# Retention of a macaron block: next chunk's scores ahead of this chunk's outputs, state product last in the sum, new state behind all four decay products

**Profiler page.** The page is one execution under the profiler, slowest core; times in us unless marked ns, Lnnn a source line. Parts: engine busy times, 40 slices in busy tenths (PEclk is TensorE's granted clock), DMA queues, the critical chain, the costliest instruction groups (busy, mean ns, idle before and its releaser), DMA issues. The chain is left out here.

```text
span 1933.3 us, 30370 instructions
## 1 busy us (share of the span) xinstructions
PE 1676.1 (87%) x10673; PEld 952.5 (49%) x10673; DVE 1468.5 (76%) x2501; ACT 947.0 (49%) x1798; POOL 355.7 (18%) x698
## 2 busy tenths in 40 slices
PE   5899999789999999999998899999865588885565
PEld 5788888421111111111113688888744455553354
DVE  5755555889999999999973765557688768886886
ACT  3223324368888888888886323232344311112442
POOL 5310013540000010000003200100113232333111
PEclk9999999889999999999999999999888889997888
DMA  3000001120001100110100100000000000000000
GB/s 121 1 1 0 0 0 48 51 83 21 22 28 32 35 21 22 42 33 21 37 8 9 30 24 0 0 0 1 1 0 1 1 1 2 1 1 1 1 22 22
DMA packets 25296, 35.84 MB, mean 19 GB/s; under 512 B 5808, under 2 KB 19696, under 8 KB 24672
## 3 DMA queue, kind: packets, MB, share of 16 engines
q1 hardware_dynamic: 25184, 34.38, 5.9%
HBM read 22.57 MB, written 8.78 MB: 16 GB/s over the span
## 5 line engine op out<-in xcount | busy, mean ns | idle before, releaser
L1086 DVE TENSOR_REDUCE neg_half<-PS 128x2 f32<-128x1024 f32 x512 | 601.4, 1220 | 38.6 <-PE PS L928 23.6
L1023 ACT ACTIVATE probs<-PS 128x512 f32<-128x512 f32 x1024 | 528.9, 603 | 112.3 <-PE PS L939 112.2
L502 ACT ACTIVATE shared<-PS 128x512 f32<-128x512 f32 x256 | 152.6, 597 | 374.6 <-PE PS L411 362.6
L598 DVE TENSOR_TENSOR shared<-shared,PS 128x512 f32<-128x512 f32 x256 | 177.8, 718 | 155.9 <-ACT shared L502 154.1
L939 PE MATMUL PS<-qk_all 51*128 51x512 bf16 x1024 | 279.4, 387 | 17.0 <-ACT probs L1023 12.1
L951 PE MATMUL PS<-probs,Vg 128*32 128x512 f32 x2048 | 274.5, 608 | 0.1
L420 PEld LDWEIGHTS PS<-wd,shared 128*128 128x128 f32 x2048 | 249.0, 192 | 11.1 <-issue 0.5
L420 PE MATMUL PS<-wd,shared 128*128 128x128 f32 x2048 | 250.3, 276 | 0.0
L939 PEld LDWEIGHTS PS<-qk_all 51*128 51x128 bf16 x1024 | 71.7, 93 | 337.1 <-ACT probs L1023 318.6
L928 PE MATMUL PS<-qk_all 48*128 48x512 bf16 x1024 | 194.1, 391 | 17.5 <-DVE neg_half L1086 15.1
L606 DVE SCALAR_TENSOR_TENSOR x<-PS,gates,x 128x128 f32 (+1 forms) x512 | 146.8, 368 | 69.4 <-PE PS L420 69.4
(11 more groups left out here) (209 smaller groups left out, 2133.5 us busy)
## 6 DMA issues: line engine op xcount, KB each, us to landing
split<-qk_all SPq DMA_DIRECT2D x16, 384.0 KB, 3.3
qk_all<-split SPq DMA_DIRECT2D x64, 96.0 KB
qk_all<-split SPq DMA_DIRECT2D x64, 64.0 KB
qk_all<-split SPq DMA_DIRECT2D x64, 32.0 KB
shared<-OTs SPq DMA_DIRECT2D x60, 32.0 KB
probs<-in_ret_const SPq DMA_DIRECT2D x1, 1538.5 KB, 6.7
qk_all<-negT SPq DMA_DIRECT2D x96, 4.0 KB, 1.7
SC<-inverse SPq DMA_DIRECT2D x3, 512.0 KB, 5.1
```

The lines of the kernel that those rows point to most:

```text
L502: act.activation(sg[:, f, :], bank(f), ACT.Silu).then_inc(s["silu"], 1)
L598: dve.tensor_tensor(h[:, FCH * (e % 2) + f, :], sg[:, f, :], bank(2 + f), ALU.mult).then_inc(s["h"], 1)
L1023: act.activation(probs[:, n % 2, STRIPS * strip + pair, :], bank(RING_AT + use % RING), ACT.Exp, scale=ATT_SCALE).then_inc(s["exped"], 1)
L1086: dve.tensor_reduce(neg_half[m % 2][:, i % 2, :, at], bank(use_bank(i, m), 2).rearrange("p (s w) -> p s w", s=STRIPS), AX.X, ALU.max, nega ...
```

**Starting point.**

| | us |
|---|---|
| median of 3 runs | 1945.7 (1944.68 to 1946.38) |
| the profiled execution | 1935.43 |
| its span | 1933.3 |
| PE busy / DVE busy / ACT busy / POOL busy | 1676.1 / 1468.5 / 947.0 / 355.7 |
| first decay product to last output copy of retention | 1563.65 to 1753.81, 190.16 long |

**Reference program.**

```python
def _L1_attn_ref(x, Wq, Wk, Wv, gn_weight, gn_bias, Wout):   # B, L, D_MODEL = 4, 1024, 128; 16 heads of 8
    Q = jnp.einsum('bld,hde->bhle', x, Wq)
    K = jnp.einsum('bld,hde->bhle', x, Wk)
    V = jnp.einsum('bld,hde->bhle', x, Wv)
    Dm = _decay_mask(Lq)                     # gamma_h ** (l - m) where l >= m, else 0
    scores = jnp.einsum('bhle,bhme->bhlm', Q, K) * Dm[None] / math.sqrt(HEAD_DIM)
    out = jnp.einsum('bhlm,bhme->bhle', scores, V)
    ...                                      # mean and variance by head over all of L, scale, bias
    return combined @ Wout

x = x + 0.5 * _L0_ffn_ref(_layernorm(x), ...)     # mixture of experts
x = x + _L0_attn_ref(_layernorm(x), ...)
x = x + 0.5 * _L0_ffn_ref(_layernorm(x), ...)
x = x + 0.5 * _L1_ffn_ref(_layernorm(x), ...)     # fp4 quantised
x = x + _L1_attn_ref(_layernorm(x), ...)          # retention, the stage that is changed
x = x + 0.5 * _L1_ffn_ref(_layernorm(x), ...)
```

**Patch.** The projections run three chunks ahead (three buffers for queries, keys, values and their decayed forms), and the decay products get two buffers. TensorE issues the scores of chunk k+1, then the outputs of chunk k with the state product last, the state update of k, the projections of k+3 and the transpose of k+4. VectorE makes the four decay products of k, then the state from chunk k-1's update, then the masks of k+2 and the normalised tokens of k+5. The rolled loop over batches 1 and 2 is written out. The rest of the diff is the same work under new indices.

```diff
-        rxn, rxT, qd, kd = (carve(2 * P).rearrange("p (u w) -> p u w", u=2) for _ in range(4))
-        pj = carve(8 * P).rearrange("p (u w) -> p u w", u=2)
+        rxn, rxT = (carve(2 * P).rearrange("p (u w) -> p u w", u=2) for _ in range(2))
+        qd, kd = (carve(3 * P).rearrange("p (u w) -> p u w", u=3) for _ in range(2))
+        pj = carve(12 * P).rearrange("p (u w) -> p u w", u=3)
...
-        pd = shared[:, 0:HG * JH * P].rearrange("p (g j l) -> p g j l", g=HG, j=JH)
+        pd = shared[:, :].rearrange("p (u g j l) -> p u g j l", u=2, g=HG, j=JH)
...
+            def score(k):
+                pe.wait_ge(s["masked"], k + 1)
+                for g in range(HG):
+                    wait(pe, s["decayed"], HG * (k - 1) + g + 1)
+                    pe.matmul(bank(g), kT[g * 32:(g + 1) * 32, k % 3, :], qm[g * 32:(g + 1) * 32, k % 2, :, :],
+                              start=True, stop=True).then_inc(s["scoreT"], 1)
+
+            def outputs(k):
+                b, c = k // BT, k % BT
+                wait(pe, s["o"], k)
+                pe.wait_ge(s["vm"], k + 1)
+                pe.wait_ge(s["decayed"], HG * (k + 1))
+                for j in range(JH):
+                    for g in range(HG):
+                        last = pe.matmul(bank(6)[g * 32:(g + 1) * 32, 0:P], vm[:, k % 2, j, g * 32:(g + 1) * 32],
+                                         pd[:, k % 2, g, j, :], start=(j == 0), stop=(c == 0 and j == JH - 1),
+                                         skip_group_check=True)
+                if c > 0:
+                    pe.wait_ge(s["state"], b * STATES + c)
+                    last = pe.matmul(bank(6)[:, 0:P], state[:, :], qd[:, k % 3, :], start=False, stop=True, skip_group_check=True)
+                last.then_inc(s["o_ps"], 1)
 
             def average(b):
                 pe.wait_ge(s["moments"], b + 1)
                 return pe.matmul(bank(7)[:, 3 * P:3 * P + 2], k_avg, moments[:, :], start=True, stop=True)
 
+            def update(k):
+                b, c = k // BT, k % BT
+                if c == BT - 1:
+                    return
+                if c == 0:
+                    wait(pe, s["state"], b * STATES)
+                if b > 0 and c == 1:
+                    average(b - 1)
+                if b > 0 and c in Y_CHUNKS:
+                    pe.wait_ge(s["cn"], b)
+                    for j in range(2):
+                        t = 2 * (c - Y_CHUNKS[0]) + j
+                        pe.matmul(bank(7)[:, (1 + j) * P:(2 + j) * P], cn[:, t * P:(t + 1) * P], wout[:, :], start=True, stop=True)
+                pe.matmul(bank(7)[:, 0:P], kd[:, k % 3, :], vs[:, k % 3, :], start=True, stop=True).then_inc(s["update"], 1)
...
+            transposeT(0)
+            transposeT(1)
+            project(0)
+            project(1)
+            transposeT(2)
+            project(2)
+            transposeT(3)
+            score(0)
+            for k in range(CHUNKS_ALL):
+                if k + 1 < CHUNKS_ALL:
+                    score(k + 1)
+                outputs(k)
+                update(k)
+                if k + 3 < CHUNKS_ALL:
+                    project(k + 3)
+                if k + 4 < CHUNKS_ALL:
+                    transposeT(k + 4)
...
+            turned(0)
+            turned(1)
+            projected(0)
+            projected(1)
+            turned(2)
+            projected(2)
+            turned(3)
+            for k in range(CHUNKS_ALL):
+                b, c = k // BT, k % BT
+                act.wait_ge(s["o_ps"], k + 1)
+                act.activation(ro[:, outputs_of(b) + c * P:outputs_of(b) + (c + 1) * P], bank(6)[:, 0:P], ACT.Copy).then_inc(s["o"], 1)
+                if k + 3 < CHUNKS_ALL:
+                    projected(k + 3)
+                if k + 4 < CHUNKS_ALL:
+                    turned(k + 4)
...
+                    ln_finish(pool, 5, (b - 1) * 2)
+                if b > 1 and c == 0:
+                    ln_finish(pool, 5, (b - 2) * 2 + 1)
+            ln_finish(pool, 5, (BATCH - 2) * 2 + 1)
...
-                wait(dve, s["o_ps"], k - 1)
-                dve.tensor_tensor(qd[:, u, :], o[:, 0:P], k_qd, ALU.mult)
-                dve.tensor_tensor(kd[:, u, :], o[:, 2 * P:3 * P], k_kd, ALU.mult).then_inc(s["masked"], 1)
+                wait(dve, s["o_ps"], k - 2)
+                dve.tensor_tensor(qd[:, k % 3, :], o[:, 0:P], k_qd, ALU.mult)
+                dve.tensor_tensor(kd[:, k % 3, :], o[:, 2 * P:3 * P], k_kd, ALU.mult).then_inc(s["masked"], 1)
...
+            def decay(k, g):
+                dve.wait_ge(s["scoreT"], HG * k + g + 1)
+                dve.tensor_tensor(pd[:, k % 2, g, :, :].rearrange("p j l -> p (j l)"), bank(g), k_decay[:, g * GW:(g + 1) * GW],
+                                  ALU.mult).then_inc(s["decayed"], 1)
+            def new_state(k):
+                b, c = k // BT, k % BT
+                if c == BT - 1:
+                    return
+                dve.wait_ge(s["update"], b * STATES + c + 1)
+                if c == 0:
+                    dve.tensor_tensor(state[:, :], bank(7)[:, 0:P], k_blk, ALU.mult).then_inc(s["state"], 1)
+                    return
+                own(dve.tensor_tensor(rtmp[:, :], bank(7)[:, 0:P], k_blk, ALU.mult))
+                if b > 0 and c == 1:
+                    group_variance(b - 1)
+                if b > 0 and c in Y_CHUNKS:
+                    at = c - Y_CHUNKS[0]
+                    if at == 2:
+                        dve.wait_ge(s["added"], len(Y_CHUNKS) * (b - 1) + at)
+                    xs = x[:, (b - 1) * BT + 2 * at:(b - 1) * BT + 2 * at + 2, :].rearrange("p t c -> p (t c)")
+                    dve.tensor_tensor(xs, bank(7)[:, P:3 * P], xs, ALU.add).then_inc(s["added"], 1)
+                dve.wait_ge(s["o_ps"], k + 1)
+                dve.scalar_tensor_tensor(state[:, :], state[:, :], k_g128, rtmp[:, :], ALU.mult,
+                                         ALU.add).then_inc(s["state"], 1)
+                if b > 0 and c == Y_CHUNKS[2]:
+                    ln_stats(dve, (b - 1) * 2)
+
             dve.wait_ge(ld["ret"], 32)
+            norm(0)
+            norm(1)
+            norm(2)
+            masks(0)
+            norm(3)
+            masks(1)
+            norm(4)
+            for k in range(CHUNKS_ALL):
+                b, c = k // BT, k % BT
+                wait(dve, s["o_ps"], k - 1)
+                for g in range(HG):
+                    decay(k, g)
+                if k > 0:
+                    new_state(k - 1)
+                if b > 0 and c == 3:
+                    group_affine(b - 1)
+                if k + 2 < CHUNKS_ALL:
+                    masks(k + 2)
+                if b > 0 and c == 0:
+                    group_moments(b - 1)
+                if b > 0 and c == BT - 1:
+                    dve.wait_ge(s["added"], len(Y_CHUNKS) * b)
+                    ln_stats(dve, (b - 1) * 2 + 1)
+                if k + 5 < CHUNKS_ALL:
+                    norm(k + 5)
```

More of the change, by code:

```diff
@@ L1552, in macaron @@
         STATES = BT - 1
-        NORM_LINKS, STATE_LINKS = 9, BT - 2
         RET_ADDED = (BATCH - 1) * len(Y_CHUNKS) + 2
         CHUNKS_ALL = BATCH * BT
[L1557 to L1562, removed]
         def outputs_of(b):
@@ L1569, in ret_pe, with transposeT, project @@
             s = ret
-            def transposeT(k, u):
+            def transposeT(k):
                 pe.wait_ge(s["xn"], k + 1)
                 wait(pe, s["pj"], k - 1)
-                pe.transpose(bank(4 + u)[:, 0:P], rxn[:, u, :], ident[:, :]).then_inc(s["xT_ps"], 1)
-            def project(k, u):
+                pe.transpose(bank(4 + k % 2)[:, 0:P], rxn[:, k % 2, :], ident[:, :]).then_inc(s["xT_ps"], 1)
+            def project(k):
                 pe.wait_ge(s["xT"], k + 1)
[L1578 to L1581, removed]
+                o, xt = bank(4 + k % 2), rxT[:, k % 2, :]
+                pe.matmul(o[:, 0:P], wret[:, 0:C], xt, start=True, stop=True)
+                pe.matmul(o[:, P:2 * P], wret[:, C:2 * C], xt, start=True, stop=True)
+                pe.matmul(o[:, 2 * P:4 * P], xt, wret[:, C:3 * C], start=True, stop=True).then_inc(s["proj"], 1)
@@ L1585, in average @@
                 return pe.matmul(bank(7)[:, 3 * P:3 * P + 2], k_avg, moments[:, :], start=True, stop=True)
[L1587 to L1623, removed]
@@ L1625, in ret_pe @@
-            transposeT(0, 0)
-            project(0, 0)
-            batches(pe, batch)
+            def update(k):
[12 more added lines that the diff above has]
+                pe.matmul(bank(7)[:, 0:P], kd[:, k % 3, :], vs[:, k % 3, :], start=True, stop=True).then_inc(s["update"], 1)
@@ L1639, in ret_act, with turned, projected @@
             s = ret
-            def chunk_in(k, u):
+            def turned(k):
                 act.wait_ge(s["xT_ps"], k + 1)
-                act.activation(rxT[:, u, :], bank(4 + u)[:, 0:P], ACT.Copy).then_inc(s["xT"], 1)
+                act.activation(rxT[:, k % 2, :], bank(4 + k % 2)[:, 0:P], ACT.Copy).then_inc(s["xT"], 1)
```

(82 more changed lines are left out.)

**Estimate beforehand.** The prediction took VectorE's own work to bound retention's chunks. It summed 20 us of idle time back, plus 2 moved ahead, minus 3 at the start: 1945.7 - 19 = 1926.7, or 1927 us, range 1919 to 1937.

**After the run.** Run time went down by 0.87%.

| | before | after |
|---|---|---|
| median, us | 1945.7 (1944.68 to 1946.38, 5 runs) | 1928.25 (1923.99 to 1934.71, 5 runs) |
| profiled execution, us | 1935.43 | 1923.99 |
| its span, us | 1933.3 | 1922.2 |
| retention, first decay product to last output copy, us | 190.16 | 167.90 |

The ratio of after to before is 0.9913, with a 95% interval of 0.9893 to 0.9933: the change makes the kernel 17.45 us faster on the medians, 13 to 21 us by the interval. Stages that the change does not touch differ by up to 10 us between executions: the last sum that retention waits for begins at 1554.39 us in the profile before, at 1563.08 in the one after, and at 1564.82 in that of the kernel before with nothing but its rolled loop written out. So what happened inside retention is read from its own stretch.

What follows compares the result with a forecast made beforehand.

Steps and rivals of the forecast that it cites:

- VectorE's two waits on TensorE: In retention's chunks, VectorE waits 12.5 us for the state update and 9.0 us for scores; the change removes both.
- VectorE as the floor: In retention's chunks, no arithmetic is removed, so VectorE's own work, 163.97 of 190.16 us, sets the floor.
- small stops: Inside retention, 6 us of VectorE's 26.2 us idle time was left as new small stops, an estimate; 20 come back.
- 2 us of work in front of the loop: One more chunk's masks and three more normalised chunks move ahead of the loop, about 2 us.
- the longer start: Before the first score, two more projections and transposes with their copies were estimated to cost 3 us more.
- The stops of the rolled loop: Stops of 3.8 us, twice, and 4.2 us should shrink with values made earlier and the rolled loop written out.
- two stops of the outputs for GpSimd: In retention, outputs waited twice for GpSimd, 3.8 us each; expected to shrink.
- one of 4.2 us put down to issue: In retention, one stop of 4.2 us, attributed to instruction issue, was expected to shrink.
- The way to slower: Written-out code stops the engines as at the 4.2 us stop; six such stops give 1952 us; slower had chance 0.02.
- Little back from the masked queries: VectorE's masked queries in retention take 899 ns on the mean; little of that was expected back.

**Why the prediction was right.**

The forecast was 1927 us in a range of 1919 to 1937; 1928.25 was measured. The mechanism, VectorE's two waits on TensorE taken away, was right. That the number lies within 1.3 us is in part luck: the terms of the sum were each off by 2 us or so, and some steps beside it were wrong.

**The main cause.** The kernel became 17.45 us faster because VectorE, which bounds the chunks of retention, no longer waits for TensorE. In the profiles its idle time between the first decay product and the last output copy fell from 26.2 us (163.97 busy of 190.16) to 8.4 us (159.53 busy of 167.90). Its wait for scores went from 9.0 to 0.2 us and that for the state's update from 12.5 to 1.3 us. With TensorE's next scores put back behind the outputs, VectorE waited 36.5 us for scores and the kernel took 1962.8 us; with the new state put in front of the decay products, it waited 76.4 us for the update and the kernel took 1997.42 us. Both orders are needed together: the new kernel with either of them undone is slower than the kernel before. As its outputs wait for all four decay products, neither variant is the old order, and these times do not price the two moves one by one. TensorE's granted clock brought nothing of the gain: in that stretch it was 0.96 on the mean before and 0.93 after.

**VectorE as the floor.** That no arithmetic is removed, and that VectorE's own work is what remains, was right, although the profile before shows TensorE as the busier of the two (166.42 us against 163.97). A second copy of VectorE's masked queries, 20.5 us of work, made the kernel 20.9 us slower than the change alone; a second copy of TensorE's widest projection, about 14 us of work by estimate, left it at 1927.85 us. TensorE's busy time rose by only 5.6 us there, at a granted clock of 0.95 against 0.93, so that run does not show 14 us of free time.

**The terms of the sum.** The forecast left 6 us of small stops and got 20 back; 8.4 were left and 17.8 came back. It moved 2 us of work in front of the loop, with three normalised chunks where the counts inside show two (29 before, 27 after); VectorE's busy time inside fell by 4.4 us. It charged 3 us for the longer start, and this term was mis-sized too: from the last sum that retention waits for to the first decay product the kernel before took 9.26 us (1554.39 to 1563.65) and the new one 9.94 (1563.08 to 1573.02), 0.7 more. The added projections ran in time in which TensorE had waited: before its first scores it stood 2.67 us for the masks in the kernel before. The two profiles together give 17.8 + 4.4 - 0.7 = 21.5 us within retention, against 19 forecast. The medians give 17.45, with 13 to 21 by the interval. Where the difference lies is open. The profile after is the fastest of its five runs, and from that sum to the last output copy its 177.84 us are the shortest on record: the runs with the state product first and with the projection doubled, which took the same time by their medians, took 181.38 and 182.31 us there.

**The stops of the rolled loop.** The forecast let the written-out code share in the gain, with two stops of the outputs for GpSimd and one of 4.2 us put down to issue. That step was wrong: written out alone, in the old order, the kernel took 1945.74 us, ratio 1.0007 (0.9988 to 1.0026), and both stops for GpSimd stayed, at 3.3 us each. The 4.2 us were no third stop either: in the kernel before, the matmuls of the outputs stood 3.76 and 3.54 us until GpSimd's product of the values was done, and the 4.2 us are the weight loads of the first of these two. The new kernel has one such stop left, 3.1 us. The way to slower, that written-out code would stop the engines, did not happen.

**The state product last in the sum.** The forecast gave it no price of its own. Put back to the front, the kernel took 1926.01 us, so it is worth nothing measurable; TensorE's outputs then waited for the new state twice, 1.8 us in all.

**Little back from the masked queries.** This held only on balance. Their mean fell from 899 to 774 ns, some 3.8 us over 30 products, but the new state's rose from 345 to 432, 2.1 us over 24. In steady chunks of the first batch they took 1.11 us before, beside GpSimd's product, and 0.68 after, when that product runs beside the decay products.

**What to carry to other kernels.**

When two engines hand a chunk back and forth, find the one that bounds the loop and read its idle time: here running ahead brought back 17.8 of VectorE's 26.2 us. Busy time alone did not tell which engine that was, as TensorE's was the higher; doubling a piece of work on each did. One move without its partner can cost more than both bring (34.6 and 69.2 us over the new kernel here, against 17.45 gained), so judge the order of both engines as a whole. A move that costs nothing to keep, as the state product's place here, need not have brought anything.

**What the runs showed of the hardware.**

A VectorE product of two SBUF tensors that meets a GpSimd product can take several times its time. In the kernel after, two products of 128x128 that take 0.28 us elsewhere took 1.36 and 1.35 us while two of GpSimd's value products ran:

```profile
1668.64 0.69 DVE L1712 TENSOR_TENSOR qk_all<-qk_all,probs 128x512 f32<-128x512 f32 x1
1669.24 1.36 DVE L1715 TENSOR_TENSOR qk_all<-qk_all,probs 128x128 f32<-128x128 f32 x1
1670.53 1.35 DVE L1716 TENSOR_TENSOR qk_all<-qk_all,probs 128x128 f32<-128x128 f32 x1
...
1669.10 2.62 POOL L1683 TENSOR_TENSOR qk_all<-qk_all,probs 128x512 f32<-128x512 f32 x2
```

The Trainium skill, "SBUF — State Buffer", section "Who interferes with whom", says that a VectorE instruction with two SBUF inputs and a GpSimd instruction that reads SBUF exclude each other, and that the later one waits for the whole of the other. The trace agrees: each of the two ends 0.2 us or less after one of GpSimd's two products, which took 1.31 and 1.35 us. The decay products, with one input in PSUM, kept their time: 44 of the 128 ran beside a value product, and none took over 0.69 us. In the loop after, nine products of two SBUF tensors were lengthened so, by 9 us in all against their medians (an estimate). These 9 us are part of VectorE's 159.53, the floor of this order.

TensorE's granted clock also followed the order of work. It was 0.93 on the mean in the loop after, 0.90 with the scores behind the outputs and 0.78 with the new state in front of the decay products; in that last loop the same 32 matmuls took 1.08 us where the clock was 1.00 and 1.94 us where it was 0.50. Waiting alone does not order these: TensorE waited 54.1 us for decay products in the loop with 0.90, and 28.6 us (24.9 ahead of scores, 3.7 ahead of outputs) in that with 0.78. What made the difference was not tried.
